# Gathering the first eight groups of a graph kernel from x while the table is made, and loading node numbers in 512-byte runs

## What was changed

Pool gathers the rows of the first eight groups (32 indirect DMAs) from x itself during prep, into a tile `got` that both phases now share. For that the first 128 groups' source numbers are loaded, turned and written to srci ahead of the rest. In layer 0 Pool has nothing to gather for these groups; TensorE transposes the raw rows, ScalarE copies them to rawT, TensorE multiplies them by the upper half of W_msg on top of the edge product, and VectorE adds b_msg in place of the gathered row. Pool's clearing of `sums` and its float copy of the source numbers go to ScalarE, which clears 512 columns beside each batch; the count row is cleared by a DMA from `sums`. The node numbers come in two loads of whole rows of 128 numbers (192 runs of 512 bytes) at the start of layer 0, in place of five loads that picked every fourth number, four of them at the end of layer 0; the registers are now read from them with a stride of four.

```diff
@@ -52,6 +52,8 @@
 SPREAD = 12
 SLOTS = 8
 AHEAD = 6
+HEAD = SLOTS
+ZERO = 512
 COLS = 4
...
@@ -197,7 +199,8 @@
         sums = sb("sums", [P, SUMS])
         table_t = sb("table_t", [P, SUMS])
         row = table_t[0:1, :]
-        xs = sb("xs", [1 + COLS, OWN_GROUPS, P], I32)
+        shared = sb("shared", [P, OWN_GROUPS * P], I32)
+        xs = shared[0:2 * J, :].rearrange("a (m r) -> a m r", r=P)
...
@@ -218,6 +221,8 @@
         b2_row = sb("b2_row", [1, D])
         table_of = sb("table_of", [1, 2])
         one_eps = sb("one_eps", [P, 2])
+        nil = sb("nil", [P, 1])
+        got = sb("got", [P, SLOTS, J, D])
         GA, BE, BCV, BU, BM, G1, B1 = range(7)
 
         def rows_of(t, start, part):
...
@@ -259,8 +264,8 @@
             due_i = sb("due_i", [1, PACE * BATCHES], I32, ph)
             due = sb("due", [1, PACE * BATCHES], F32, ph)
             xb = sb("xb", [P, 8, J, D], F32, ph)
-            xT = sb("xT", [P, 2, J, P], F32, ph)
-            tb = sb("tb", [P, 4, J, D], F32, ph)
+            tb = shared[:, 0:4 * GROUP].bitcast(F32).rearrange("p (s j d) -> p s j d", s=4, j=J)
+            xT = shared[:, 4 * GROUP:6 * GROUP].bitcast(F32).rearrange("p (s j d) -> p s j d", s=2, j=J)
             vrows = sb("vrows", [6, D], F32, ph)
...
@@ -292,12 +299,12 @@
                     (vrows[2:6, :], b1.rearrange("(q n) -> q n", n=D)), (b2_row[:], as_row(b2))]
             assert len(late) <= 12
             flat = [dst, src]
-            EVAC = [(w, q) for w in range(2) for q in range(QUADS)]
+            EVAC = [(w, q) for w in range(2) for q in range(w, QUADS)]
 
             def tiles_beside(t):
...
@@ -327,16 +334,21 @@
                     pool.iota(win_i[:], pattern=[[1, WINDOW]], base=0, channel_multiplier=0).then_inc(iota_ok, 1)
                     pool.iota(due_i[:], pattern=[[GROUP, BATCHES], [0, PACE]], base=FIRST_N * J, channel_multiplier=0
                               ).then_inc(iota_ok, 1)
-                    pool.wait_ge(ids_in[1], 16 * 4)
-                    pool.tensor_copy(idf[:, 1, 0:QUADS - 1, :], ids[:, 1, 0:QUADS - 1, :]).then_inc(srcf_ok, 1)
-                    pool.tensor_copy(idf[0:QROWS[-1], 1, QUADS - 1, :], ids[0:QROWS[-1], 1, QUADS - 1, :]
-                                     ).then_inc(srcf_ok, 1)
-                    pool.memset(row, 0.0).then_inc(zero_ok, 1)
-                    pool.memset(sums[:], 0.0).then_inc(zero_ok, 1)
+                    pool.wait_ge(first_ok, 1)
+                    for g in range(HEAD):
+                        for j in range(J):
+                            pool.indirect_dma_start(
+                                out=got[:, g, j, :], out_offset=None, in_=x,
+                                in_offset=bass.IndirectOffsetOnAxis(ap=srci[:, g, j:j + 1], axis=0)
+                            ).then_inc(head_in[g], 16)
                     pool.wait_ge(rel_ok, 1)
                     tail = rel[:, GROUPS - 1, :]
                     pool.affine_select(out=tail, in_=tail, compare_op=ALU.is_ge, fill=-1.0, base=TAIL_E - 1,
                                        pattern=[[0, J]], channel_multiplier=-1).then_inc(rel_ok, 1)
+                    for g in range(HEAD):
+                        pool.wait_ge(head_in[g], 16 * J)
+                    nums = [s.num for s in head_in]
+                    pool.dma_reset(range(min(nums), max(nums) + 1))
 
                 @block.scalar
                 def _(_):
...
@@ -345,8 +357,9 @@
                     short = E - (GROUPS - 1) * GROUP
                     r = QROWS[-1] - 1
                     whole = QUADS - 1
+                    act.dma_start(ids[:, 1, 0, :], src[0:P * GROUP].rearrange("(g e) -> g e", e=GROUP)).then_inc(first_in, 16)
                     for w in range(2):
-                        act.dma_start(ids[:, w, 0:whole, :], flat[w][0:whole * P * GROUP]
+                        act.dma_start(ids[:, w, w:whole, :], flat[w][w * P * GROUP:whole * P * GROUP]
                                       .rearrange("(q g e) -> g q e", g=P, e=GROUP)).then_inc(ids_in[w], 16)
                         act.dma_start(ids[0:r, w, whole, :], flat[w][whole * P * GROUP:(whole * P + r) * GROUP]
                                       .rearrange("(g e) -> g e", e=GROUP)).then_inc(ids_in[w], 16)
...
@@ -363,16 +376,37 @@
                         act.wait_ge(x_t, st.done(i, k))
                         act.copy(xT[:, k % 2, :, 0:part], ps_x[k % 2][:, :, 0:part]).then_inc(x_c, 1)
 
+                    def clear_sums(i, k):
+
+                        to = sums[:, bass.ds(st.item(i, k) * ZERO, ZERO)] if is_loop(i) or k < SUMS // ZERO else \
+                            sums[:, k * ZERO:SUMS]
+                        act.copy(to, spread(nil[:], [P, ZERO if is_loop(i) or k < SUMS // ZERO else SUMS - k * ZERO])
+                                 ).then_inc(zero_ok, 1)
+
                     def weights(t):
+
+                        if t == 4:
+                            act.wait_ge(ids_in[1], 16 * 4)
+                            act.copy(idf[:, 1, 1:whole, :], ids[:, 1, 1:whole, :]).then_inc(srcf_ok, 1)
+                            act.copy(idf[0:QROWS[-1], 1, whole, :], ids[0:QROWS[-1], 1, whole, :]).then_inc(srcf_ok, 1)
 
                         for to, what in late[2 * (t - 2):2 * (t - 1)] if t >= 2 else []:
                             act.dma_start(to, what).then_inc(weights_in, 16)
 
-                    st.run(act, BATCHES, [(0, copy_x)], beside=weights)
+                    act.wait_ge(const_ok, 10)
+                    st.run(act, BATCHES, [(0, copy_x), (0, clear_sums)], beside=weights)
+                    act.wait_ge(zero_ok, BATCHES)
+                    act.dma_start(row, sums[0:1, :]).then_inc(row_in, 16)
+                    act.wait_ge(row_in, 16)
 
                 @block.tensor
                 def _(_):
                     pe.wait_ge(ident_ok, 2)
+                    pe.wait_ge(first_f, 1)
+                    first = idf[:, 1, 0, :].rearrange("g (p j) -> g j p", j=J)
+                    for j in range(J):
+                        last = pe.transpose(ps_s[:, j * P:(j + 1) * P], first[:, j, :], ident[:])
+                    last.then_inc(first_t, 1)
                     pe.wait_ge(early_in, 32)
 
                     def transpose_x(i, k):
...
@@ -400,6 +434,8 @@
                                 pe.wait_ge(lobc_ok, q + 1)
                                 if q >= 1:
                                     pe.wait_ge(small_ev, q)
+                                else:
+                                    pe.wait_ge(first_ok, 1)
                                 pe.transpose(ps_s[:, 0:P], lo_bc[:, q, :], ident[:]).then_inc(small_t, 1)
 
                             if n >= 2:
...
@@ -433,11 +469,17 @@
                     dve.memset(one_eps[:, 1:2], EPS).then_inc(const_ok, 1)
                     dve.memset(lo[:], 0.0).then_inc(const_ok, 1)
                     dve.memset(hi[:], 0.0).then_inc(const_ok, 1)
+                    dve.memset(nil[:], 0.0).then_inc(const_ok, 1)
                     dve.wait_ge(iota_ok, 2)
                     dve.tensor_copy(win0[:], win_i[:]).then_inc(const_ok, 1)
                     dve.tensor_copy(win[:], win_i[:]).then_inc(const_ok, 1)
                     dve.tensor_copy(due[:], due_i[:]).then_inc(const_ok, 1)
-                    dve.wait_ge(const_ok, 9)
+                    dve.wait_ge(const_ok, 10)
+                    dve.wait_ge(first_in, 16)
+                    dve.tensor_copy(idf[:, 1, 0, :], ids[:, 1, 0, :]).then_inc(first_f, 1)
+                    dve.wait_ge(first_t, 1)
+                    dve.tensor_copy(srci[:, 0:P, :].rearrange("p g j -> p j g"), ps_s[:].rearrange("p (j g) -> p j g", j=J)
+                                    ).then_inc(first_ok, 1)
                     dve.wait_ge(ids_in[0], 16 * 4)
                     dve.tensor_copy(idf[:, 0, 0:QUADS - 1, :], ids[:, 0, 0:QUADS - 1, :]).then_inc(idf_ok, 1)
                     dve.tensor_copy(idf[0:QROWS[-1], 0, QUADS - 1, :], ids[0:QROWS[-1], 0, QUADS - 1, :]
...
@@ -550,6 +591,29 @@
                 half_put = [sem(f"half_put{h}") for h in range(2)]
                 numbers_in = sem("numbers_in")
 
+            if raw_bank is not None:
+                rawT = sb(L + "rawT", [P, 2, J, P], F32, ph)
+                raw_t, raw_c = sem("raw_t"), sem("raw_c")
+
+            def is_head(i, k):
+
+                return raw_bank is not None and not is_loop(i) and k < HEAD
+
+            def transpose_raw(i, k):
+                if not is_head(i, k):
+                    return
+                se.reuse(pe, raw_c, i, k, 1)
+                for j in range(J):
+                    last = pe.transpose(raw_bank[:, j, :], got[:, k, j, :], ident[:])
+                last.then_inc(raw_t, 1)
+
+            def copy_raw(i, k):
+                if not is_head(i, k):
+                    return
+                se.reuse(act, pre_ok, i, k, 2)
+                act.wait_ge(raw_t, k + 1)
```

(102 more changed lines are left out.)

## The program it belongs to

```python
# layer 0
msg = relu(concatenate([x[src], edge_attr]) @ W_msg + b_msg)
summed, counts = segment_sum(msg, dst, n), segment_sum(ones, dst, n)
h = concatenate([x, summed / max(counts, 1)]) @ W_upd + b_upd
x = layernorm(x + relu(layer_norm(h) * gamma + beta + x))
# layer 1
hW = gelu(layer_norm(x, g1, b1ln)) @ W_conv
agg = segment_sum(hW[src] * dinv[src] * dinv[dst], dst, n)      # loops added
f = gelu(gelu(layer_norm(x + agg + b_conv) @ W1 + b1) @ W2 + b2)
out = layernorm(x + x + f)
```

## The kernel as it stood

| | |
|---|---|
| time, median of 3 runs | 3886.8 us (3885.46 to 3889.01) |
| the profiled execution: its own time, its span | 3883.74 us, 3879.8 us |
| busy share of the span: PE, DVE, ACT, POOL | 65%, 50%, 47%, 73% |
| Pool's first gather of layer 0, and its last | 72.64 us, 1995.37 us |
| VectorE's last addition to the counts in layer 0 | ends near 2008.1 us |
| Pool in 2100 to 3000 us | 722 gathers, 680.19 us busy |
| last store issued | 3872.32 us |

### Its profile

How to read it: one execution, slowest core, us unless ns; L and a number is a source line. 1 busy time by engine, 2 the same in 40 slices (tenths; PEclk the granted TensorE clock), 3 DMA queues, 4 the chain that set the end, 5 groups by cost and what they waited for, 6 DMA issues and landing times. The chain is left out here.

```text
span 3879.8 us, 104413 instructions
## 1 busy us (share of the span) xinstructions
PE 2515.2 (65%) x15247; PEld 2244.8 (58%) x15247; DVE 1955.7 (50%) x9756; ACT 1829.7 (47%) x10061; POOL 2843.3 (73%) x2999
## 2 busy tenths in 40 slices
PE   5777777767777776777665556556655655655655
PEld 5666666767666666666554445445544544544544
DVE  4445544554445444554354555555555555555552
ACT  2333333333333333333335665665665666666662
POOL 4777777777777777777747777777777777777774
PEclk7888877787877888878775555655555655655656
DMA  7444444344444444444642222222222222222221
GB/s 186 118 115 117 118 122 116 113 119 121 116 113 116 124 117 113 116 118 119 101 84 61 61 64 62 63 64 62 60 67 61 61 67 61 61 67 61 61 66 42
DMA packets 207403, 354.39 MB, mean 91 GB/s; under 512 B 78282, under 2 KB 86229, under 8 KB 206788
## 3 DMA queue, kind: packets, MB, share of 16 engines
q0 software_dynamic: 95552, 195.88, 20.1%
q10 hardware_dynamic: 58798, 104.82, 9.6%
q1 hardware_dynamic: 52438, 48.44, 4.8%
HBM read 323.28 MB, written 25.60 MB: 90 GB/s over the span
## 5 line engine op out<-in xcount | busy, mean ns | idle before, releaser
L590 POOL DMA_INDIRECT both_got<-table,both_idx x2986 | 2818.6, 944 | 983.1 <-issue 883.8
L752 PE MATMUL both_window<-both_hot,both_got 128*128 128x64 f32 x3128 | 690.9, 397 | 755.0 <-issue 443.4
L752 PEld LDWEIGHTS both_window<-both_hot,both_got 128*128 128x128 f32 x3128 | 643.1, 305 | 824.5 <-issue 534.9
L686 ACT COPY both_cols_t<-table_t 128x1 f32 x7680 | 819.0, 187 | 477.2 <-issue 476.2
L686 DVE COPY both_cols_t<-table_t 128x1 f32 x4608 | 553.1, 154 | 409.4 <-issue 408.5
L774 DVE TENSOR_TENSOR both_msg<-both_ps_p,both_got 128x512 f32<-128x512 f32 x391 | 270.0, 690 | 926.8 <-DMA both_got<-table,both_idx 730.1
L719 ACT ACTIVATE both_msg<-both_msg 128x512 f32<-128x512 f32 x391 | 246.1, 629 | 969.8 <-DVE both_msg L774 958.0
L752 PE MATMUL both_window<-both_hot,both_msg 128*128 128x64 f32 x3128 | 474.8, 303 | 304.9 <-DVE both_hot L763 151.5
L752 PEld LDWEIGHTS both_window<-both_hot,both_msg 128*128 128x128 f32 x3128 | 451.0, 222 | 340.2 <-DVE both_hot L763 168.6
L732 PE MATMUL both_ps_p<-wm,both_eaT 128*128 128x128 f32 x3128 | 509.5, 317 | 0.0
L732 PEld LDWEIGHTS both_ps_p<-wm,both_eaT 128*128 128x128 f32 x3128 | 478.1, 233 | 0.0
(11 more groups left out here) (138 smaller groups left out, 2059.9 us busy)
## 6 DMA issues: line engine op xcount, KB each, us to landing
both_ea<-in_edge_attr ACTq DMA_DIRECT2D x390, 256.0 KB
both_single<-table SPq DMA_DIRECT2D x5888, 0.5 KB
both_got<-table,both_idx POOLq DMA_INDIRECT x2986
xb<-in_x SPq DMA_DIRECT2D x24, 256.0 KB, 6.4
table<-tb SPq DMA_DIRECT2D x24, 256.0 KB, 3.8
both_xb<-in_x SPq DMA_DIRECT2D x24, 256.0 KB
x_dram<-both_x SPq DMA_DIRECT2D x24, 256.0 KB
table<-both_u SPq DMA_DIRECT2D x24, 256.0 KB
```

The lines of the kernel that those rows point to most:

```text
L590: pool.indirect_dma_start(out=got[:, s, j, :], out_offset=None, in_=table, in_offset=bass.IndirectOffsetOnAxis(ap=idx[:, s, j:j + 1], axis ...
L686: copied = act.copy(to, row_of) if eng is act else dve.tensor_copy(to, row_of)
L752: last = pe.matmul(win_sum[k % 2], rows, hot[:, k % 4, j, :], start=(j == 0), stop=(j == J - 1))
```

## A guess before measuring

The prediction took Pool's gathers, one every 1.25 us, to bound both layers. Savings of 25 us net on gathers, 6 us in prep and 4 us on node numbers made 35 us, giving 3852 us, 8 times in 10 between 3838 and 3869 us.

## On the chip

The kernel now needs 30.4% more time.

The kernel takes 5067.06 us (median; 5063.77 to 5078.82), against 3887.84 us for the kernel before, timed beside it: a ratio of 1.304, 95% interval 1.3017 to 1.3062. It is 30% slower. The profiled execution has a span of 5064.6 us, against 3879.8 us.

What follows compares the result with a forecast made beforehand.

Steps and rivals of the forecast that it cites:

- Pool sets the time in both layers: Layers 0 and 1: Pool starts one gather every 1.25 us and hardly waits, so its start and gather count matter.
- The sum: Whole kernel: net 25 us from Pool's gathers, 6 us from prep and 4 us from node numbers, 35 us saved.
- the strongest way to the other side: Layer 1: ScalarE's 960 strided reads take half as long again, up to 260 us, giving 3950 us; chance of slower 0.07.
- 32 gathers leave Pool's row, worth 40 us, and end before prep does: Prep: 32 gathers of 1.25 us move into Pool's idle time there, saving 40 us at no cost to prep.
- Pool starts about 10 us later into layer 0, behind the add of the first group: Start of layer 0: Pool's first gather, for group 8, waits for the add of group 0, costing about 10 us.
- Another 5 us lost from group 15 to 16: Layer 0: eight more matmuls slow consumers to about 5 us a raw group, so Pool loses another 5 us.
- Prep ends 6 us earlier without Pool's memset: Prep: VectorE's 7.33 us row copy no longer delays batches, about 6 us earlier, less what ScalarE's clearing takes.
- The new loads bring the consumers 4 us closer at the end of layer 0: End of layer 0: with 512-byte runs the consumers, 12.7 us behind the last gather, end about 4 us closer.

## Afterwards

### Why the prediction was wrong

The main cause of the measured outcome is the register read with a stride. Each of the 2,272 reads of eight node numbers takes about three times as long as before: 1.77 us for 0.55 on ScalarE, 1.84 for 0.60 on VectorE, 1.83 for 0.69 on SyncE. With everything of the change kept but those reads made of aligned neighbours (so that they take the wrong nodes), the kernel took 3842.9 us; with the stride it took 5067.06 us. The traces of these two divide the 1224 us between their spans: 259 us in layer 0 (Pool's first gather of layer 1 at 1998.30 and at 2257.27 us), where only SyncE reads numbers, and 965 us in layer 1 (1842.1 us and 2807.3 us long), where ScalarE sets the pace: in 2300 to 4900 us it waited for no other engine, and Pool waited for it.

**Pool sets the time in both layers.** Right before the change and in the kernels with fast reads. With slow reads it is off the critical path in part: waits that end with ScalarE's copy of the indices grew from 92.3 us to 1415 us.

**The sum left the reads at their old cost.** This is the step that failed. The forecast of 3852 us gave the stride nothing and put it aside as the strongest way to the other side. The trace before held no read with a stride, so it could neither bear that out nor refute it; what it did hold was ScalarE's read at 547 ns ahead of each eight copies, 960 times in an engine 47% busy before these reads are counted. That made the term the largest at risk, and it was given a chance of 0.07.

The mechanism of that way was the right one, but its price was too low throughout. It took half as long again for a read (0.27 us more), and the run showed 1.22 us more. Of the 260 us that this makes on ScalarE it let 100 us through to the time; of the 960 x 1.22 = 1171 us that came, layer 1 grew by 965 us, since ScalarE had little to spare. And it looked at ScalarE in layer 1 alone, and left out SyncE, which reads in both layers. In layer 0 SyncE, which also fetches 128 single rows for every 16 groups, had only about 6 us of slack in the 78.6 us that Pool needs for 16 groups; 16 slow reads add 18.2 us. The period of 16 groups grew by 12.2 us; 22 times in layer 0 ScalarE waited 17.65 to 22.82 us for the single rows, and 22 such periods make 268 us, where layer 0 lost 259 us. With the stride taken out of ScalarE's and VectorE's reads but kept in SyncE's, Pool's first gather of layer 1 came at 2261.35 us; with it kept in ScalarE's and VectorE's reads alone, that gather came at 1999.64 us and the kernel took 4802.71 us.

The Trainium skill's page "DMA: Bandwidth & Descriptors", in "Latency and other measured facts", puts the floor of such a load near 600 ns. The fast form here agrees with it (0.55 to 0.69 us); the slow form took about three times as much, 1.77 to 1.84 us. The Trainium skill's page "Runtime: NRT & Kernel Launch", in "Instruction fetch mechanics", gives about 200 ns a register for loads from HBM, even in bulk. For a read from SBUF in the slow form, 1.77 us over eight registers is 0.22 us a register, close to that, and in the fast form it is 0.07 us. That the slow form fetches its numbers one by one would fit both; no run here shows it.

**32 gathers leave Pool's row, worth 40 us, and end before prep does.** Right. The last of them began at 48.83 us, and prep ended near 66.9 us. From its first gather of layer 0 to its last Pool took 1922.7 us before, and 1882.8 us with all of the change but fast reads: 39.9 us less.

**Pool starts about 10 us later into layer 0, behind the add of the first group.** About right. Prep ended at about 66.9 us in the change, and Pool's first gather came at 79.26 us; before, the start came 1.1 us after ScalarE's first copy of indices, now 12.4 us after it, so 11.3 us are given back.

**Another 5 us lost from group 15 to 16.** Wrong. The raw groups took 3.9 us each and not 5, and Pool had no gap there. TensorE's granted clock, 0.55 in 60 to 75 us with 5.6 us of matmuls in them, was 0.88 in 75 to 90 us and 0.94 in 90 to 120 us, near the upper of its two levels (2.4 GHz), and not half as the forecast had allowed for. These 5 us are most of what the kernel with fast reads gained above the forecast.

**Prep ends 6 us earlier without Pool's memset.** About right: the first copy of indices came at 66.85 us, 71.49 us before, 4.6 us less. VectorE's copy of one row, which took 7.33 us while the memset ran, took 0.35 us without it.

**The new loads bring the consumers 4 us closer at the end of layer 0.** About right. Pool's wait between the layers was 40.52 us before; with all of the change but fast reads it is 35.65 us, 4.9 us less. With the gathers in prep but the old loads it is 41.64 us, 6.0 us more than with the new ones. One more effect was missed: once Pool starts only behind the add of group 0, the edges of group 1 came late while the old first load was under way, and Pool had a gap of 5.94 us, which is not there with the new loads. So the new loads are worth 9.6 us by the medians (3852.52 less 3842.9; the runs of the former spread from 3845.57 to 3854.51). The terms of the sum together were worth 41 us (3884.07 for the kernel before, timed beside it, to 3842.9) where 35 had been forecast.

### What to carry to other kernels

A load that is made cheaper for the DMA engines can make every later read of it dearer, and the reads are counted in thousands: price the form of the read, not the load alone. Instructions that the profile doesn't count as busy (register reads, DMA issues) are seen as "issue" before the instruction behind them; add them to an engine's busy time before calling it free, and do so for the engine that only issues DMAs as well. When numbers come in an order that does not suit the reader, it would be worth trying to reorder them once in SBUF, so that the reads stay neighbours on a 16-byte start; that wasn't tried here.

### What the runs showed of the hardware

- A read of eight int32 numbers from SBUF into registers took 0.55 us on ScalarE, 0.60 on VectorE and 0.69 on SyncE when they were neighbours from a multiple of 16 bytes, and 1.77, 1.84 and 1.83 us when every fourth was taken; neighbours that began 4 bytes past such a multiple took 1.78 us on ScalarE and 1.85 us on VectorE, and those 8 and 12 bytes past were slow as well (1.77 us on ScalarE, 1.85 us on VectorE).
- In the two strides tried it made no difference how far apart the numbers are: 1.765 us on ScalarE for every second number and for every fourth.
- Two engines whose reads slow down don't add up where one of them sets the pace: with SyncE's reads slow as well, layer 1 took 2544.4 us, and 2546.8 us with SyncE's fast.
- VectorE's copy of one row of 391 numbers took 7.33 us while Pool's memset ran, and 0.35 us in the kernel without that memset.
